# Transposing normalised x with eight DMA transposes on the sync queue, not on TensorE

**Trace summary.** One profiled execution on the slowest core, in us unless ns is written; L12 is line 12 of the kernel. 1 busy time (PEld: TensorE's weight loads), 2 busy tenths in 40 slices (PEclk: granted clock), 3 DMA queues, 4 the chain that ended last, 5 costly groups with the idle time before them and its releaser, 6 DMA issues.

```text
span 2197.2 us, 62349 instructions
## 1 busy us (share of the span) xinstructions
PE 2152.9 (98%) x24658; PEld 1272.4 (58%) x24658; DVE 1648.2 (75%) x3146; ACT 1082.3 (49%) x1847; POOL 1054.4 (48%) x994
## 2 busy tenths in 40 slices
PE   5999999999999999999999999999999999999998
PEld 3655566555566555565555665555665556655555
DVE  7777777877777777777777777777777777777775
ACT  4554544554445545444545455554445444455543
POOL 5444455444454444554444544445544445544454
PEclk8999999999999999999999999999999999999999
DMA  3111111111102111112111021211111110111111
GB/s 121 41 60 59 38 31 46 58 58 46 50 20 58 58 58 38 37 41 58 58 50 46 20 58 58 58 38 40 37 58 58 53 43 20 58 58 58 38 39 40
DMA packets 59786, 107.67 MB, mean 49 GB/s; under 512 B 7792, under 2 KB 7920, under 8 KB 59760
## 3 DMA queue, kind: packets, MB, share of 16 engines
q1 hardware_dynamic: 59760, 107.30, 16.2%
HBM read 72.68 MB, written 34.60 MB: 49 GB/s over the span
## 4 chain that ended last, share of the span: by engine, by line
PE 89%; DVE 7%; issue 2%; ACT 1%; DMA 0%; DVEq 0%; POOL 0%; POOLq 0%; ACTq 0%
PE ps_r L790 38%; PE ps_o L790 16%; PE ps_o L972 5%; PE ps_y L944 5%; PE ps_y L925 5%; PE ps_r L910 5%; PE ps_y L790 4%; PE ps_r L755 3%; PE ps_t L934 2%; PE ps_t L958 2%; PE ps_y L833 2%; DVE u_pair L658 1%; DVE stats L536 1%; DVE u_abs L665 1%; PE ps_r L849 1%
## 5 line engine op out<-in xcount | busy, mean ns | idle before, releaser
L332 POOL TENSOR_TENSOR u_round<-u_pair 128x256 f32<-128x256 f32 x256 | 180.8, 728 | 398.0 <-DVE u_pair L658 396.1
L455 ACT ACTIVATE phi_e<-ps_r,g_neg 128x512 f32<-128x512 f32 x256 | 175.9, 687 | 370.9 <-PE ps_r L790 366.4
L702 DVE TENSOR_TENSOR a_sb<-ps_r,causal 128x512 f32<-128x512 f32 x512 | 317.5, 682 | 37.6 <-PE ps_r L910 37.6
L339 POOL TENSOR_TENSOR o_sb<-both,xb 128x512 f32<-128x512 f32 x128 | 162.1, 1266 | 338.4 <-DVE both L550 338.4
L370 POOL TENSOR_TENSOR s_diag<-s_sum,head_block 128x512 f32<-128x512 f32 x128 | 177.2, 1384 | 218.5 <-DVE s_sum L723 218.5
L630 DVE SCALAR_TENSOR_TENSOR phi_k<-phi_e,phi_scale,phi_z 128x512 f32<-128x512 f32 x128 | 161.9, 1265 | 127.6 <-ACT phi_e L460 127.6
L517 ACT ACTIVATE ffn<-ps_o,tok_scale 128x512 f32<-128x512 f32 x128 | 88.1, 688 | 297.9 <-PE ps_o L972 151.0
L385 POOL TENSOR_TENSOR y_lo<-y_sb,y_hi 128x512 f16<-128x512 f32 x128 | 148.3, 1158 | 124.3 <-ACT y_hi L504 124.3
L639 DVE TENSOR_TENSOR_SCAN z_cum<-phi_k,z_carry 128x512 f32<-128x512 f32 x128 | 195.9, 1530 | 8.1 <-DVE phi_k L630 0.5
L457 ACT ACTIVATE phi_z<-ps_r,phi_scale,g_qk 128x512 f32<-128x512 f32 x256 | 197.2, 770 | 0.0
L790 PE MATMUL ps_r<-xt_hi,wk_hi 128*128 128x512 f16 x512 | 194.1, 379 | 2.0 <-DVE wp_lo L601 2.0
(11 more groups left out here) (192 smaller groups left out, 4588.7 us busy)
## 6 DMA issues: line engine op xcount, KB each, us to landing
x_in<-in_L_attn_x_dram SPq DMA_DIRECT2D x32, 1024.0 KB, 6.8
z_cum<-den_rows SPq DMA_DIRECT2D x128, 256.0 KB, 5.0
out_dram<-o_sb SPq DMA_DIRECT2D x32, 1024.0 KB, 5.2
phi_q<-in_L_attn_Wq_dram SPq DMA_DIRECT2D x1, 1024.0 KB, 7.0
phi_k<-in_L_attn_Wk_dram SPq DMA_DIRECT2D x1, 1024.0 KB, 9.2
z_cum<-in_L_attn_Wv_dram SPq DMA_DIRECT2D x1, 1024.0 KB, 11.4
v_tok<-in_L_attn_Wp_dram SPq DMA_DIRECT2D x1, 1024.0 KB, 13.5
a_sb<-in_L_ffn_weight_dram SPq DMA_DIRECT2D x1, 1024.0 KB, 14.4
```

The lines of the kernel that those rows point to most:

```text
L332: pool.tensor_tensor(u_round[:, t, half * (E // 2):(half + 1) * (E // 2)].rearrange("p (b n) -> p b n", b=2), u_pair[:, t % 2, 0, :, :], u ...
L339: pool.tensor_tensor(o_sb[:, t, :], both[:, 0, :], xb[:, t, :], ALU.add).then_inc(o_ready, 1)
L455: act.activation(phi_e[:, m % 2, :], ps_p[m % 2], ACT.Relu, scale=g_neg[:, w:w + 1]).then_inc(parts, 1)
L702: dve.tensor_tensor(a_sb[:, m, :].rearrange("p (h n) -> p h n", h=HPB), ps_r[:, :, m * CHUNK:(m + 1) * CHUNK], causal[:, :].unsqueeze(1).b ...
```

**Timings so far.**

| what | before |
|---|---|
| time, median of 3 runs | 2200.48 us (2199.99 to 2201.25) |
| time of the profiled execution | 2198.96 us |
| its span | 2197.2 us |
| granted clock of TensorE, mean | 0.996 |
| PE busy | 2152.9 us, 98% |
| DVE, ACT, POOL busy | 75%, 49%, 48% |
| chain that ended last | PE 89%, DVE 7%, issue 2%, ACT 1%, DMA 0% |
| DMA queue, share of 16 engines | 16.2% |

**Computes.**

```python
def reference(x, Wq, Wk, Wv, Wp, bp, weight):
    xn = (x - mean(x)) / sqrt(var(x) + 1e-5)
    q, k, v = xn @ Wq.T, xn @ Wk.T, xn @ Wv.T           # 16 heads, chunks of 128 tokens
    phi_q, phi_k = elu(q) + 1, elu(k) + 1
    A   = tril(phi_q @ phi_k.T)                          # inside a chunk
    num = A @ v + phi_q @ S_prev                         # S_prev: sum of phi_k.T @ v of earlier chunks
    den = A.sum(-1) + phi_q @ Z_prev + 1e-6
    attn = (num / den) @ Wp.T + bp
    xh  = xn @ hadamard(512)
    ffn = quantise_4bit(xh) @ ternary(weight).T
    return x + attn + ffn
```

**Change tried.** Layer norm's scale now carries the factor 1024 (`X_SCALE`), and ACT normalises each tile twice, once into f16 (`xh`, the high part by token) and once into f32 (`xn`). DVE subtracts the two into `xl` (f16, by token). SP issues eight transposing DMAs per group, four for `xh` and four for `xl`, each from 128 tokens by 512 features to 128 features by 4 by 128 tokens, into `xt_hi` and `xt_lo`. The four high ones wait for all four `xh` tiles and for the last v product of the group, the four low ones for all four `xl` tiles; the next group's key product waits for all eight. PE's transposes of `xn`, ACT's `high_part` and DVE's reading of PSUM fall away. DVE's low parts move from the last chunk to behind chunks 1 and 2.

```diff
--- before.py
+++ after.py
@@ -104,6 +104,8 @@
         rstd = sb("rstd", [P, TILES], F32)
         mean_neg = sb("mean_neg", [P, TILES], F32)
         shift = sb("shift", [P, TILES], F32)
+        xh = sb("xh", [P, TILES, E], F16)
+        xl = sb("xl", [P, TILES, E], F16)
         xt_hi = sb("xt_hi", [P, KC, GROUP], F16)
         xt_lo = sb("xt_lo", [P, KC, GROUP], F16)
 
@@ -160,7 +162,7 @@
         ps_y = [bank("ps_y0"), bank("ps_y1")]
         ps_t, ps_o = bank("ps_t"), bank("ps_o")
         ps_qt, ps_kv = ps_t[:].bitcast(F16)[:, 0:E], ps_t[:, E // 2:E // 2 + KC * HEAD_DIM]
-        ps_p = ps_x = [ps_r[:, h, :] for h in range(HPB)]
+        ps_p = [ps_r[:, h, :] for h in range(HPB)]
         ps_tern, ps_k = [ps_t[:], ps_p[3]], [ps_p[1], ps_p[2], ps_p[3], ps_p[0]]
         ps_w = [ps_y[0][:], ps_y[1][:], ps_o[:], ps_t[:]]
 
@@ -186,9 +188,10 @@
         ln_rstd = sem("ln_rstd")
         xn_ready = sem("xn_ready")
         xb_ready = sem("xb_ready")
-        xt_full = sem("xt_full")
+        x_turned = sem("x_turned")
         xhi_ready = sem("xhi_ready")
         xlo_ready = sem("xlo_ready")
+        xhi_first, xlo_first = sem("xhi_first"), sem("xlo_first")
         q_full, k_full = sem("q_full"), sem("k_full")
         v_full, u_full = sem("v_full"), sem("u_full")
         a_full = sem("a_full")
@@ -256,6 +259,18 @@
             sp.dma_start(raw_ffn, w_ffn.rearrange("(c p) e -> p c e", p=P)).then_inc(w_loaded[4], 16)
             sp.dma_start(bp_row[:], b_p.rearrange("(a e) -> a e", a=1).broadcast_to([P, E])).then_inc(bp_loaded, 16)
 
+            def turn_x(hi_ready, lo_ready, tiles):
+                sp.wait_ge(signs_loaded, 16)
+                sp.wait_ge(hi_ready, tiles)
+                for t in range(TILES):
+                    sp.dma_start(xt_hi[:, :, cols(t)], xh[:, t, :], transpose=True).then_inc(x_turned, 16)
+                sp.wait_ge(signs_loaded, 16)
+                sp.wait_ge(lo_ready, tiles)
+                for t in range(TILES):
+                    sp.dma_start(xt_lo[:, :, cols(t)], xl[:, t, :], transpose=True).then_inc(x_turned, 16)
+
+            turn_x(xhi_first, xlo_first, TILES)
+
             def store(i):
                 sp.wait_ge(o_ready, TILES * (i + 1))
                 sp.dma_start(og[bass.ds(i, 1)].rearrange("a p t e -> p (a t) e"), o_sb[:]).then_inc(o_stored, 16)
@@ -276,6 +291,10 @@
                     sp.dma_start(den_inv[h * HEAD_DIM:(h + 1) * HEAD_DIM, :, :],
                                  den_rows[h:KC * HPB:HPB, :].unsqueeze(0).broadcast_to([HEAD_DIM, KC, GROUP])
                                  ).then_inc(inv_loaded, 16)
+                if not last:
+                    sp.wait_ge(signs_loaded, 16)
+                    sp.wait_ge(v_full, TILES * (i + 1))
+                    turn_x(xhi_ready, xlo_ready, TILES * (i + 1))
 
             over_groups(sp, step)
             store(groups - 1)
@@ -412,23 +431,18 @@
             act.wait_ge(signs_loaded, 16)
             act.activation(had[:], signs[:], ACT.Copy).then_inc(had_done, 1)
 
-            def high_part(i, t):
-                act.wait_ge(xt_full, TILES * i + t + 1)
-                wait(act, v_full, TILES * i)
-                act.activation(xt_hi[:, :, cols(t)], ps_x[t].rearrange("p (c n) -> p c n", c=KC),
-                               ACT.Copy, scale=X_SCALE).then_inc(xhi_ready, 1)
-
-            def layer_norm_apply(i, t):
+            def layer_norm_apply(i, t, hi_ready):
 
                 if t == 0:
                     act.wait_ge(ln_rstd, 2 * (i + 1))
+                    wait(act, x_turned, 16 * 2 * TILES * i)
+                act.activation(xh[:, t, :], x_in[:, t, :], ACT.Identity, scale=rstd[:, t:t + 1],
+                               bias=shift[:, t:t + 1]).then_inc(hi_ready, 1)
                 act.activation(xn[:, t, :], x_in[:, t, :], ACT.Identity, scale=rstd[:, t:t + 1],
                                bias=shift[:, t:t + 1]).then_inc(xn_ready, 1)
 
             for t in range(TILES):
-                layer_norm_apply(0, t)
-            for t in range(TILES):
-                high_part(0, t)
+                layer_norm_apply(0, t, xhi_first)
 
 
             act.wait_ge(w_scales, 12)
@@ -517,11 +531,8 @@
                     act.activation(ffn[:, j % 2, :], ps_o[:], ACT.Copy,
                                    scale=tok_scale[:, j:j + 1]).then_inc(ffn_drained, 1)
                     if j < 2 and not last:
-                        layer_norm_apply(i + 1, 2 * j)
-                        layer_norm_apply(i + 1, 2 * j + 1)
-                if not last:
-                    for t in range(TILES):
-                        high_part(i + 1, t)
+                        layer_norm_apply(i + 1, 2 * j, xhi_ready)
+                        layer_norm_apply(i + 1, 2 * j + 1, xhi_ready)
                 y_high(TILES - 1)
 
             over_groups(act, step)
@@ -540,7 +551,7 @@
                     dve.bn_aggr(mv[:, t, :], stats[:, t, :]).then_inc(ln_stats, 1)
                 dve.wait_ge(ln_stats, 10 * i + 2 * TILES)
                 wait(dve, ln_rstd, 2 * i)
-                dve.tensor_scalar(var_eps[:], mv[:, :, 1], LN_EPS, None, ALU.add).then_inc(ln_stats, 1)
+                dve.tensor_scalar(var_eps[:], mv[:, :, 1], LN_EPS, X_SCALE ** -2, ALU.add, ALU.mult).then_inc(ln_stats, 1)
                 dve.tensor_scalar(mean_neg[:], mv[:, :, 0], -1.0, None, ALU.mult).then_inc(ln_stats, 1)
 
             def add_projections(i, t):
@@ -550,11 +561,9 @@
                 dve.scalar_tensor_tensor(out=both[:, 0, :], in0=ps_o[:], scalar=g_out[:, 0:1],
                                          in1=ffn[:, t % 2, :], op0=ALU.mult, op1=ALU.add).then_inc(both_ready, 1)
 
-            def low_part(i, t):
-                dve.wait_ge(xhi_ready, TILES * i + t + 1)
-                dve.scalar_tensor_tensor(out=xt_lo[:, :, cols(t)], in0=ps_x[t].rearrange("p (c n) -> p c n", c=KC),
-                                         scalar=X_SCALE, in1=xt_hi[:, :, cols(t)],
-                                         op0=ALU.mult, op1=ALU.subtract).then_inc(xlo_ready, 1)
+            def low_part(i, t, lo_ready):
+                dve.wait_ge(xn_ready, TILES * i + t + 1)
+                dve.tensor_tensor(xl[:, t, :], xn[:, t, :], xh[:, t, :], ALU.subtract).then_inc(lo_ready, 1)
 
             for t in range(TILES):
                 layer_norm_stats(0, t)
@@ -566,7 +575,7 @@
                 dve.wait_ge(w_loaded[w], 16)
                 dve.tensor_reduce(w_abs[:, w:w + 1], raw[w], AXIS.XY, ALU.max,
                                   apply_absolute_value=True).then_inc(w_abs_done, 1)
-                low_part(0, w)
+                low_part(0, w, xlo_first)
 
             dve.wait_ge(w_max_done, 1)
             dve.tensor_scalar(w_abs[:], w_pow[:], 2.0 ** -100, None, ALU.max).then_inc(w_scales, 1)
@@ -732,14 +741,11 @@
                         add_projections(i, j - 2)
                     if j == 2:
                         quantise(3)
-                    if j == TILES - 1 and not last:
-                        low_part(i + 1, 0)
-                        low_part(i + 1, 1)
                     add_state(j)
                     divide(j)
-                if not last:
-                    low_part(i + 1, 2)
-                    low_part(i + 1, 3)
+                    if not last and 1 <= j <= 2:
+                        low_part(i + 1, 2 * j - 2, xlo_ready)
+                        low_part(i + 1, 2 * j - 1, xlo_ready)
                 add_projections(i, TILES - 2)
 
             over_groups(dve, step)
@@ -747,17 +753,7 @@
 
         @block.tensor
         def _(pe):
-            def transpose_x(i, t):
-                pe.wait_ge(xn_ready, TILES * i + t + 1)
-
-                wait(pe, a_ready, TILES * KC * i)
-                for k in range(KC):
-                    last_t = pe.transpose(ps_x[t][:, cols(k)], xn[:, t, k * P:(k + 1) * P], ident[:])
-                last_t.then_inc(xt_full, 1)
-
             pe.wait_ge(const_pool, 8 + HPB)
-            for t in range(TILES):
-                transpose_x(0, t)
 
             n = 0
             for w in range(4):
@@ -803,7 +799,7 @@
                     for y, wt in ((y_hi, wp_hi), (y_hi, wp_lo), (y_lo, wp_hi))]).then_inc(wp_full, 1)
 
             def step(i, first, last):
-                pe.wait_ge(xlo_ready, TILES * (i + 1))
+                pe.wait_ge(x_turned, 16 * 2 * TILES * (i + 1))
 
                 for (hi, lo), full, w in (((wk_hi, wk_lo), k_full, 1), ((wq_hi, wq_lo), q_full, 0)):
                     for m in range(KC):
@@ -973,13 +969,7 @@
                                        start=(k == 0), stop=(k == KC - 1))
                     mm.then_inc(ffn_full, 1)
                     key_values(j)
-                    if j == TILES - 1 and not last:
-                        transpose_x(i + 1, 0)
-                        transpose_x(i + 1, 1)
                     chunk_values(j)
-                if not last:
-                    transpose_x(i + 1, 2)
-                    transpose_x(i + 1, 3)
```

**Forecast.** TensorE, 98% busy with 89% of the chain, was taken to bound every group; -2.1 + 0.75 = -1.3 us per group, some -42 us over 32 groups, gave about 2157 us, between 2125 and 2345.

**Effect.** Run time went up by 1.6%.

The changed kernel takes 2235.28 us (2233.82 to 2236.25), against 2200.48 us before: a ratio of 1.0156, 95% interval 1.0144 to 1.0169, 35 us slower. The profiled span is 2234.5 us at a mean granted clock of 0.999, so TensorE's clock is no part of it. PE is busy 2095.3 us (94%) instead of 2152.9 us: the transposes are gone, and PE stands still instead.

A forecast was written before the change was run, and what follows sets the result against it.

The forecast's parts named there:

- TensorE's transposes are worth about 2.1 us per group: TensorE's transposes of xn (line 755): 3% of its chain, about 66 us, 2.1 us for each of 32 groups, removed.
- The DMA transposes stay hidden: DMA queue: four transposing DMAs of 128 KB take an estimated 5.6 us, within about 8 us for the low four.
- The strongest way to a slower time: Transposing DMAs at 2.5 us each, in turn, end near 1053 us; TensorE waits over 5 us per group; near 2330 us.
- ACT's second normalisation delays chunk 1 by about 0.75 us: Two more 0.75 us activations make chunk 1's qt copy about 1.0 us later; TensorE stands still about 0.75 us.
- in chunk 2 an output projection covers the delay: In chunk 2 TensorE has an output projection to do during ScalarE's same delay, so no standstill was added there.
- The low parts are ready near 1039.5 us: Low parts ready after chunk 2's division and two subtractions, about 8 us before the next key product near 1047.5 us.
- The subtractions keep their length: Unstated assumption about the low-part subtractions; the prediction only dated their end near 1039.5 us and gave no changed duration.
- the first two terms: Per group: -2.1 us for TensorE's removed transposes and +0.75 us for its standstill in chunk 1, together -1.3 us.
- the upper end: 2345 us, top of the stated range; the slow-DMA case was put near 2330 us; slower overall had chance 0.42.

**Why the prediction was wrong.**

The forecast was about 2157 us, faster than before; the time is 2235 us, slower. The main cause of the loss is one that the forecast put at nothing: DVE's four low-part subtractions per group, which now stand between the divisions and the masks of chunks 2 and 3, and which take nearly twice as long there because they run beside a product of POOL. Without them the kernel took 2154.9 us, 80 us less. With all of them in place, but POOL's product beside them cut to one column, it took 2167.7 us, 68 us less. So about 68 of the 80 us come from running beside POOL, and 12 from the place alone.

- **TensorE's transposes are worth about 2.1 us per group.** Right. With the subtractions and ACT's second normalisation both out, the kernel took 2136.5 us, 64 us under the kernel before, which is 2.06 us in each of 31 groups.
- **The DMA transposes stay hidden.** Right, and this was the only doubt to which the forecast gave a time on the slower side. One of 128 tokens by 512 features takes 1.27 us to issue and lands 2.5 us after its issue; four take about 6.3 us, where the forecast had an estimate of 5.6 us, and the last is there some 1.6 us before the next key product. The strongest way to a slower time, over 2 us for each in turn and a wait of 5 us per group, did not come about. In the run without either piece of DVE and ACT work all eight DMAs were still there and the time was 2136.5 us, so they slow no engine that sets the time. The Trainium skill, "SBUF — State Buffer", section "Who interferes with whom", says that a DMA never contends with a compute engine. Those 64 us, equal to the time of the transposes taken away, agree with it.
- **ACT's second normalisation delays chunk 1 by about 0.75 us, and in chunk 2 an output projection covers the delay.** Right in kind, a little large: the distance from the division of chunk 0 to that of chunk 1 grew from 4.48 to 5.09 us, by 0.61 us, and PE stands for ACT's copy of `qt` once per group, 0.43 us each time. With the second normalisation cut to one column the kernel took 2215.6 us, 20 us less than with it.
- **The low parts are ready near 1039.5 us, "after the division behind chunk 2 and two subtractions".** Here the step failed. The subtractions were used only to date the DMAs that wait for them; that they occupy DVE ahead of the masks had no term in the sum. Before, the first pair of low parts stood behind an idle time of 2.81 us. In their new place there is less room: from the start of the division behind chunk 1 to the start of `both`, for which PE's feed-forward product waits, DVE had 4.03 us, of which the division and the masks take 2.99. A pair took 1.20 us from its start to the next instruction's, and does not fit into the 1.04 us that are left. The rest, some 0.16 us per chunk or 10 us in all, was to be seen in the trace of before; the run with POOL's product cut to one column lost 0.20 us per chunk to it. With this term alone the kernel would still have been faster than before, as that run was.
- **The subtractions keep their length.** The forecast assumed it without saying so, and this is what turned the sign. The subtraction used to read one operand from PSUM and took 0.68 us each time, also beside POOL's product of `ffn` and `ws_row`, which took its usual 1.28 us. The new one has both inputs in SBUF. Its second one takes 1.76 us while that product runs, and the product takes 1.73 us. Pair and masks then push the next division back by 1.28 and 1.29 us in the two chunks, and PE stands for 1.33 us each time, 82.4 us in the trace. With POOL's product cut to one column the pair took 1.31 instead of 2.40 us and the wait fell to 15.2 us. The trace of before had a sign of it: its `phi_k`, a DVE instruction with both operands in SBUF, took 1.86 us beside POOL's `xb` and 0.75 us with POOL idle. The Trainium skill, "SBUF — State Buffer", section "Who interferes with whom", says that a DVE instruction with two SBUF inputs contends with a GpSimd instruction that reads SBUF, because the second input comes through a shared read interface, and that one with at most one SBUF input does not contend outside certain modes. The rows agree on both counts: 0.68 us with one operand in PSUM, 1.76 us with two in SBUF, both beside POOL. That it is this interface and nothing else that the two engines wait for, no run here shows by itself.

In one sum per group, by the distances of the divisions in the two traces: -2.03 (transposes) + 0.61 (ACT) + 1.28 and 1.29 (DVE) = +1.15 us, 36 us over 31 groups, against a measured 35 us. The forecast had the first two terms, as -2.1 + 0.75; with only those it would have come out as the run without subtractions did, 2154.9 us, close to the 2157 us forecast. That the measured 2235 us lies inside the stated range of 2125 to 2345 us is luck: the upper end stood there for slow DMAs, and they were not slow.

**What to carry to other kernels.**

When work is taken off the bottleneck engine, price every instruction that the change moves to another engine in its new place: find the next instruction on that engine's queue for which the bottleneck waits, and add up the idle time ahead of it, since that is all the room there is. If an operand moves from PSUM to SBUF, look at what GpSimd does at that moment; the duration that the instruction had before may not hold. Instructions of the same kind in the trace of before can show it, as `phi_k` did here with 0.75 us alone and 1.86 us beside POOL. And a DMA that carries the doubt of a forecast deserves no more care than the small elementwise work that feeds it.

**What the hardware showed.**

- A transposing DMA of 128x512 f16 from SBUF to SBUF, issued from SP, took 1.27 us of issue and landed 2.5 us after it began to issue; four in a row were issued in 5.12 us. The load of x still landed in 6.8 us and the broadcasts in 4.8 us, but in the loop neither is issued near a transposing DMA (1015.45 and 1032.55 us against 1049.24 to 1064.31 us), so no run shows what they do to one another.
- Two DVE subtractions of 128x512 with both inputs in SBUF took 2.40 us as a pair beside POOL's product of 128x512, and 1.31 us with that product narrowed. The second of the pair took 1.76 us there and 0.68 us without the full product, and POOL's product took 1.73 instead of 1.27 us.
- A DVE subtraction with one operand in PSUM took 0.68 us beside the same product of POOL, and the product its usual 1.28 us.
